# A routed transformer block on one core: softmax division moved behind V, four weight copies moved to ScalarE, residual added in PSUM

## The edit

The softmax weights (exponentials) are transposed and multiplied with V without being divided. VectorE places the inverse sums on a 16-wide diagonal, TensorE multiplies that by a block matrix of ones, ScalarE copies the product out of PSUM, and VectorE multiplies the attended values by it. The embedding's bias for half 0, and the attention output's bias and the residual for both halves, are added by matmuls that accumulate in PSUM; statistics are taken from PSUM and ScalarE copies the rows out. VectorE takes six of half 0's eight query copies (five before), and runs half 1's inverse roots after them instead of ahead. Both halves' transposed weights are copied by ScalarE and spread four and four (five and three before). The first four expert weight copies move from VectorE to ScalarE. The numbers of filler matmuls and some banks change with this. Left out of the diff below are declarations, renamed semaphores and index arithmetic.

```diff
 BUNDLE = B1_AT + FC
 RING = 2 * ROUND
 BIAS_BANKS = (0, 2)
-Q_SHARE = 5
-P_SHARE = (5, 5)
+Q_SHARE = (6, 5)
+P_SHARE = (4, 4)
+SUM_BANKS = (7, 5)
 CONSTS = 12
-ROUTE_BANKS = (7, 2)
+PROJECT_BANKS = (1, 0)
+ROWS_BANKS = (7, 2)
+ROUTE_BANKS = (1, 2)
+EARLY = 4
 TOKEN_AT, FIRST_AT = D, D + 1
 ROW = D + 2
...
         mask16 = sb("mask16", [P, IPG])
+        same = sb("same", [P, P])
+        slots_end = HALVES * TILES * ROW
+        place16 = x_sb[:, slots_end:slots_end + SEQ]
...
@@ -292,27 +303,22 @@
...
             nc.gpsimd.memset(v_two[:], 0.0).then_inc(s_vzero, 1)
-
-            pool.wait_ge(s_rows, 16)
-            for half in range(HALVES):
-
-                pool.wait_ge(s_h, half + 1)
-                hs = slice(half * HG, (half + 1) * HG)
-                nc.gpsimd.tensor_tensor(hbo_sb[:, hs], h_sb[:, hs], rows_sb[:, 2:3].to_broadcast([P, HG, D]),
-                                        ALU.add).then_inc(s_hbo, 1)
             def scatter(half):
...
@@ -333,6 +339,7 @@
             def rows_normalised():
+                pool.wait_ge(s_res, 2)
                 pool.wait_ge(s_roots, 2)
                 for j in range(HG):
...
@@ -370,10 +377,24 @@
                             if c:
                                 pe.wait_ge(s_x0b, 16)
                         last = nc.tensor.matmul(bank[half][:, j * D:(j + 1) * D], patches_sb[:, g, c], wtok_sb[:, c],
-                                                start=(c == 0), stop=(c == KC - 1))
+                                                start=(c == 0 and half == 1),
+                                                stop=(c == KC - 1 and (half == 1 or j == HG - 1)))
                     last.then_inc(s_patch, 1)
                     if g == 0:
                         keep_running(7, 2)
+
+            def biased(to, row):
+
+                nc.tensor.matmul(bank[to][:].rearrange("p (g d) -> p g d", d=D), one_row[:],
+                                 bias_row[:, row:row + 1].to_broadcast([1, HG, D]), start=True, stop=False)
+
+            def bias_and_rows(half):
+
+                pe.wait_ge(s_h, half + 1)
+                to = PROJECT_BANKS[half]
+                biased(to, 2)
+                nc.tensor.matmul(bank[to][:].rearrange("p (g d) -> p g d", d=D), ident[:],
+                                 h_sb[:, half * HG:(half + 1) * HG], start=False, stop=False)
             def keep_running(to, count):
@@ -402,8 +423,8 @@
             def scores(half):
-                pe.wait_ge(s_qbd, Q_SHARE * (half + 1))
-                pe.wait_ge(s_qbda, (HEADS - Q_SHARE) * (half + 1))
+                pe.wait_ge(s_qbd, sum(Q_SHARE[:half + 1]))
+                pe.wait_ge(s_qbda, HEADS * (half + 1) - sum(Q_SHARE[:half + 1]))
                 pe.wait_ge(s_kt, half + 1)
                 for j in range(HG):
                     for w in range(2):
@@ -435,12 +456,19 @@
                                                     start=(w == 0), stop=(w == 1))
                 last.then_inc(s_pv, 1)
+            def spread_sums(half):
+
+                pe.wait_ge(s_inv, half + 1)
+                nc.tensor.matmul(bank[SUM_BANKS[half]][:], same[:], inverse[:, half].rearrange("p i s -> p (i s)"),
+                                 start=True, stop=True).then_inc(s_sums, 1)
+
             def project(half):
                 pe.wait_ge(s_at, half + 1)
                 for j in range(HG):
-                    last = nc.tensor.matmul(bank[(7, 0)[half]][:, j * D:(j + 1) * D], att_t[:, half, j * P:(j + 1) * P],
-                                            wqkvo[:, 3], start=True, stop=True)
+                    last = nc.tensor.matmul(bank[PROJECT_BANKS[half]][:, j * D:(j + 1) * D],
+                                            att_t[:, half, j * P:(j + 1) * P], wqkvo[:, 3],
+                                            start=False, stop=(j == HG - 1))
                 last.then_inc(s_o, 1)
...
@@ -507,7 +535,10 @@
                 r, b = divmod(n, ROUND)
                 if b == 0:
                     pe.wait_ge(s_slt, r + 1)
-                pe.wait_ge(s_wcopy, n + 1)
+                if n < EARLY:
+                    pe.wait_ge(s_wearly, n + 1)
+                else:
+                    pe.wait_ge(s_wcopy, n + 1 - EARLY)
                 if n >= 2:
                     pe.wait_ge(s_gelu, FC * (n - 1))
...
@@ -553,15 +587,19 @@
             score_rows(0)
             project_qk(1)
             centre_router()
-            keep_running(0, 6)
-
-            pe.wait_ge(s_p, 1)
+            pe.wait_ge(s_sub, 1)
+            bias_and_rows(0)
+            keep_running(0, 2)
+
+            pe.wait_ge(s_exp, 1)
             transposes(bank[3], weights_of(0), s_pT)
             project_v(1)
-            keep_running(1, 7)
+            pe.wait_ge(s_kt, HALVES)
+            pe.wait_ge(s_same, 1)
+            spread_sums(0)
+            keep_running(5, 3)
             weighted(0)
-            pe.wait_ge(s_kt, HALVES)
             project(0)
             scores(1)
             router_rows(0)
@@ -570,10 +608,12 @@
             router(0)
             rank(0)
             pe.wait_ge(s_vp, 2)
-            keep_running(0, 14)
-            pe.wait_ge(s_p, 2)
+            bias_and_rows(1)
+            keep_running(3, 10)
+            pe.wait_ge(s_exp, 2)
             transposes(bank[4], weights_of(1), s_pT)
-            keep_running(0, 10)
+            spread_sums(1)
+            keep_running(3, 3)
             weighted(1)
             project(1)
             pe.wait_ge(s_ptc, 2)
...
@@ -609,6 +650,19 @@
             nc.scalar.activation(warm[:], zeros[:, 0:1], ACT.Exp)
             act.wait_ge(s_cols, 16)
             act.wait_ge(s_const, CONSTS)
+
+            def embedded():
+
+                act.wait_ge(s_stats, 1)
+                nc.scalar.activation(h_sb[:, 0:HG], bank[0][:].rearrange("p (g d) -> p g d", d=D),
+                                     ACT.Identity).then_inc(s_h, 1)
+
+            def residual(half):
+
+                act.wait_ge(s_stats, HALVES + half + 1)
+                nc.scalar.activation(h_sb[:, half * HG:(half + 1) * HG],
+                                     bank[PROJECT_BANKS[half]][:].rearrange("p (g d) -> p g d", d=D),
+                                     ACT.Identity).then_inc(s_res, 1)
             def rows_transposed(half):
                 act.wait_ge(s_tr, half + 1)
...
@@ -641,24 +695,24 @@
                 nc.scalar.activation(e_sb[:, half], e_sb[:, half], ACT.Exp, scale=SCALE).then_inc(s_exp, 1)
             def spread_weights(half):
-                if half == 1:
-
-                    act.wait_ge(s_pT, half + 1)
-                    nc.scalar.activation(pt_sb[:, half].rearrange("p a b -> p (a b)"), bank[3 + half][:],
-                                         ACT.Identity).then_inc(s_ptc, 1)
+                act.wait_ge(s_pT, half + 1)
+                nc.scalar.activation(pt_sb[:, half].rearrange("p a b -> p (a b)"), bank[3 + half][:],
+                                     ACT.Identity).then_inc(s_ptc, 1)
                 act.wait_ge(s_ptc, half + 1)
                 for i in range(P_SHARE[half], IPG):
                     nc.scalar.activation(spread_out(half, i), pt_sb[:, half], ACT.Copy,
                                          scale=mask16[:, i:i + 1]).then_inc(s_pbda, 1)
-            def attended(half):
-                act.wait_ge(s_pv, half + 1)
-                nc.scalar.activation(att_t[:, half], bank[5 + half][:], ACT.Identity).then_inc(s_at, 1)
+            def sums_spread(half):
+
+                act.wait_ge(s_sums, half + 1)
+                nc.scalar.activation(inverse[:, half].rearrange("p i s -> p (i s)"), bank[SUM_BANKS[half]][:],
+                                     ACT.Identity).then_inc(s_sumc, 1)
             def to_router(half):
                 act.wait_ge(s_tr, HALVES + half + 1)
-                nc.scalar.activation(hh_t[:, half], bank[1 + half][:], ACT.Identity).then_inc(s_hht, 1)
+                nc.scalar.activation(hh_t[:, half], bank[ROWS_BANKS[half]][:], ACT.Identity).then_inc(s_hht, 1)
             def rows_normalised():
...
@@ -678,6 +732,11 @@
                 act.wait_ge(s_gdiff, half + 1)
                 nc.scalar.activation(th[:, half], gd[:, half], ACT.Tanh, scale=0.5).then_inc(s_th, 1)
+
+            def fetch(n):
+
+                e = act.value_load(tile_row[:, n:n + 1], min_val=0, max_val=EXPERTS - 1)
+                nc.scalar.activation(wbuf[:, n], experts[:, bass.ds(e * BUNDLE, BUNDLE)], ACT.Copy).then_inc(s_wearly, 1)
...
@@ -697,6 +756,7 @@
                     if not (first and b == 0):
                         copy_output(n - 1, 1 - par)
+            embedded()
             rows_transposed(0)
             project_q(0)
             act.wait_ge(s_kzero, 1)
@@ -706,18 +766,27 @@
             rows_transposed(1)
             project_q(1)
             exponentials(0)
+            spread_weights(0)
             project_k(1)
-            spread_weights(0)
+            sums_spread(0)
             spread_q(1)
-            attended(0)
```

(125 more changed lines are left out.)

## The program it belongs to

```python
h = einsum('bnk,dk->bnd', patches(x), W_tok) + b_tok        # k = 768
y = layernorm(h)
q, k, v = y @ Wq + bq, y @ Wk + bk, y @ Wv + bv             # split in 8 heads of 16
weights = softmax(einsum('bhqd,bhkd->bhqk', q, k) / sqrt(128))
att = einsum('bhqk,bhkd->bhqd', weights, v)
h = h + merge_heads(att) @ Wo + bo
x = layernorm(h)                                            # then a second norm with gain and bias
hn = norm(x) * ln_g + ln_b
top, idx = top_k(hn @ w_r.T + b_r, 2); gates = softmax(top)
experts = gelu(hn @ W1[e] + b1[e]) @ W2[e] + b2[e]
out = h + x + sum(gates * experts[idx])
```

## Where the time went without the edit

| what | value |
|---|---|
| time, median of 3 (us) | 138.56 (137.83 to 138.95) |
| profiled execution: time / span (us) | 138.88 / 137.1 |
| busy: TensorE, VectorE, ScalarE, GpSimd | 83%, 58%, 45%, 49% of the span |
| mean granted TensorE clock | 0.956 of full speed |
| queries of half 0 copied (L619) | starts 20.17 us, takes 0.69 |
| maximum of half 0's scores (L811) | starts 27.18 us |
| transposed weights of half 0 (L387), then copied by VectorE (L827) | 31.24 us, 31.94 us |
| statistics of half 0 after attention (L752) | start 39.51 us |
| half 0's first scatter (L324) | starts 48.31 us |
| half 1's last router matmul (L464) | ends about 63.50 us |
| first expert matmul (L515) | starts 66.75 us |
| last expert matmul (L525) | ends about 125.0 us |

### One profiled run, no edit

The page is one execution under the profiler, slowest core; times in us unless marked ns, Lnnn a source line. Parts: engine busy times, 40 slices in busy tenths (PEclk is TensorE's granted clock), DMA queues, the critical chain, the costliest instruction groups (busy, mean ns, idle before and its releaser), DMA issues.

```text
span 137.1 us, 2968 instructions
## 1 busy us (share of the span) xinstructions
PE 113.4 (83%) x1031; PEld 94.1 (69%) x1031; DVE 79.5 (58%) x272; ACT 61.7 (45%) x190; POOL 67.6 (49%) x77
## 2 busy tenths in 40 slices
PE   6989974998694868978699999999999999999100
PEld 2679943745584314654699999999699999998100
DVE  0003889677968778838479946657253546580024
ACT  2200028354816016511366776677267776677000
POOL 7901230000000077984708888877778887845500
PEclk9999999999999777799999999999999999999975
DMA  4999999999700011014601111841101331122052
GB/s 113 315 361 386 280 191 120 233 374 368 257 0 5 0 38 40 24 39 117 196 2 39 44 41 39 229 144 60 57 38 43 118 130 47 54 77 76 38 153 77
DMA packets 18413, 17.01 MB, mean 124 GB/s; under 512 B 3168, under 2 KB 14592, under 8 KB 18400
## 3 DMA queue, kind: packets, MB, share of 16 engines
q1 hardware_dynamic: 15520, 13.20, 35.7%
q0 software_dynamic: 1472, 3.03, 6.1%
q10 hardware_dynamic: 1408, 0.60, 1.6%
HBM read 11.28 MB, written 5.55 MB: 123 GB/s over the span
## 4 chain that ended last, share of the span: by engine, by line
PE 55%; DVE 14%; DMA 11%; POOL 8%; issue 4%; ACT 4%; SPq 1%; DVEq 0%; POOLq 0%; ACTq 0%
PE bank L515 19%; PE bank L525 18%; POOL sorted_x L324 7%; PE bank L372 7%; DMA x_sb<-in_x_t 4%; PE bank L501 3%; DMA x_sb<-sorted_x 2%; DMA v_sb<-pair_y 2%; DMA sorted_x<-n_sb,dest 2%; DMA pair_y<-v_sb,ids 2%; ACT hid L695 2%; DVE spread L831 2%; PE bank L433 1%; PE bank L413 1%; DVE hbo_sb L964 1%
## 5 line engine op out<-in xcount | busy, mean ns | idle before, releaser
L695 ACT ACTIVATE hid<-bank,wbuf 128x128 f32<-128x128 f32 x120 | 34.1, 369 | 20.0 <-PE bank L515 20.0
L324 POOL DMA_INDIRECT sorted_x<-n_sb,dest x16 | 20.6, 1291 | 36.8 <-DVE dest L899 28.5
L353 POOL DMA_INDIRECT pair_y<-v_sb,ids x30 | 32.5, 1083 | 11.4 <-ACT v_sb L685 6.4
L515 PE MATMUL bank<-slots_t,wbuf 128*128 128x128 f32 x240 | 31.9, 277 | 0.8 <-ACT slots_t L674 0.8
L525 PE MATMUL bank<-wbuf,hid 128*128 128x128 f32 x240 | 31.9, 276 | 0.6 <-ACT hid L695 0.6
L931 DVE COPY wbuf<-experts 128x1028 f32 x30 | 21.3, 726 | 16.0 <-PE bank L525 13.3
L515 PEld LDWEIGHTS bank<-slots_t,wbuf 128*128 128x128 f32 x240 | 29.1, 192 | 2.0 <-ACT slots_t L674 1.0
L525 PEld LDWEIGHTS bank<-wbuf,hid 128*128 128x128 f32 x240 | 29.2, 192 | 0.9 <-ACT hid L695 0.9
L381 PE MATMUL bank<-ones 128*128 128x512 bf16 x61 | 19.8, 476 | 1.2 <-POOL ones L279 1.2
L381 PEld LDWEIGHTS bank<-ones 128*128 128x128 bf16 x61 | 6.8, 117 | 8.9 <-issue 5.0
L372 PEld LDWEIGHTS bank<-wtok_sb,x_sb 128*128 128x128 f32 x96 | 11.4, 196 | 1.6 <-DMA x_sb<-in_x_t 1.3
(11 more groups left out here) (131 smaller groups left out, 124.3 us busy)
## 6 DMA issues: line engine op xcount, KB each, us to landing
experts<-in_w SPq DMA_DIRECT2D x16, 256.0 KB, 6.9
x_sb<-in_x_t SPq DMA_DIRECT2D x7, 384.0 KB, 7.0
sorted_x<-zeros SPq DMA_DIRECT2D x2, 975.0 KB, 15.9
x_sb<-sorted_x SPq DMA_DIRECT2D x2, 780.0 KB, 5.2
v_sb<-pair_y SPq DMA_DIRECT2D x6, 128.0 KB, 2.5
pair_y<-v_sb,ids POOLq DMA_INDIRECT x30
x_sb<-sorted_x SPq DMA_DIRECT2D x2, 195.0 KB, 2.7
wtok_sb<-in_w_tok SPq DMA_DIRECT2D x2, 192.0 KB, 3.3
```

The lines of the kernel that those rows point to most:

```text
L324: pool.indirect_dma_start(out=sorted_x[half], out_offset=bass.IndirectOffsetOnAxis(ap=dest[:, half, k, j:j + 1], axis=0), in_=n_sb[:, half ...
L353: pool.indirect_dma_start(out=pair_y[half], out_offset=bass.IndirectOffsetOnAxis(ap=ids[:, half, t:t + 1], axis=0), in_=y_sb[:, half, t], ...
L515: last = nc.tensor.matmul(bank[HID_BANKS[n % 2]][:, c * P:(c + 1) * P], wbuf[:, n % RING, c * P:(c + 1) * P], slots_t[:, r % 2, b * P:(b + ...
L695: nc.scalar.activation(hid[:, par, c], bank[HID_BANKS[par]][:, c * P:(c + 1) * P], ACT.Gelu, bias=wbuf[:, buf * ROUND + b, B1_AT + c:B1_AT ...
```

## Measured

The kernel now needs 4.6% more time.

| | before | after |
|---|---|---|
| time, median (us) | 138.75 (137.83 to 139.91, 4 runs) | 145.16 (144.2 to 147.68, 4 runs) |
| profiled execution: time / span (us) | 138.88 / 137.1 | 145.07 / 143.3 |
| maximum of half 0's scores starts | 27.18 | 29.34 |
| transposed weights of half 0 / matmuls of weights with V start | 31.24 / 34.79 | 34.01 / 40.16 |
| exponentials / transposed weights of half 1 start | 49.52 / 52.03 | 55.00 / 58.33 |

The ratio after to before is 1.0462 (95% interval 1.0367 to 1.0557): 6.4 us slower. The run of 147.68 us was in a slower state and is left out of the ratio. The first expert matmul comes 6.0 us later and the last one ends 6.2 us later (before it ends at 127.4, not at the 125.0 of the table ahead of the prediction), so the loss lies ahead of the experts.

A forecast was written before the change was run, and what follows sets the result against it. Bound by when the slot rows can be transposed ahead of the experts: first scatter about 4 us late less 2.5 gives 1.5, half 1 perhaps 2 late; 1.5 to 2 us lost of 138.6 gives 140.2 us, range 137.0 to 142.2.

The forecast's parts named there:

- half 1's chain, "may end 2 late": Half 1 ahead of the experts: repeats part of half 0's delay, with ScalarE copies of about 1.15 us; perhaps 2 us late.
- 4 us for half 0's first scatter: Half 0, with half 1's scores and the router behind the late attended values: first scatter starts about 4 us late.
- K's copy and the sums: Half 0's attended values: K's copy (0.7) behind four ScalarE products, then sums' matmul (0.9), three fillers (0.65): 3.6 us late.
- the roots and the bias matmuls in half 0: Half 0: half 1's roots (1.8) make the maximum 0.7 us later; two fp32 matmuls, about 0.95 each, end transposes about 1.1 later.
- the two operations of 0.69 us: VectorE's dividing of the weights and separate sum with the residual, 0.69 us each, leave the chain.
- the scatter: GpSimd's scatter of 3.61 us, neighbours about 1.1: 2.5 us back if VectorE's four weight copies beside it were the cause.
- The other side: TensorE and ScalarE absorb new work in gaps, half 0 loses 1 us, 2.5 and 1 us gained: 136.3 us; over 1% faster 0.25.

## Afterwards

### Why the prediction was wrong

**The direction and most terms of half 0 held; the path that sets the end was wrong, and with it the size.** The prediction forecast 140.2 us (137.0 to 142.2); the kernel took 145.16, 6.4 us slower than before instead of 1.6.

**The main cause.** The change put new TensorE work and new waits into the program order ahead of matmuls on the chain, in three places, and stretches of TensorE at half pace made them dearer. Putting three things back (the embedding's bias on VectorE with nine unbroken fillers at the start; half 1's K copied before the softmax weights; two instead of ten fillers ahead of half 1's transposes) and keeping all the rest of the change gives 139.54 us, 1.0035 of the kernel before (0.9997 to 1.0072), where the full change is 1.0462. Those three make 5.9 of the 6.4 us (1.0462 less 1.0035, times 138.75). The rest of the change, undivided weights, residual in PSUM and weight copies on ScalarE, then costs about nothing and gains nothing in sum.

**The term that failed: half 1's chain, "may end 2 late".** The prediction let the slot rows of half 0 set the end and had half 1's chain 2 us late at most. Its router ended 6.85 us late, and the slot rows' transposes stand behind it on TensorE. Half 1's maximum stands behind half 0's placing on VectorE, so all of half 0's delay is handed on (half 1's exponentials start 5.5 us late); the prediction's own 4 us for half 0's first scatter already ruled out 2. TensorE then added 0.8: bias and residual took 3.8 us and ten fillers 4.0, at a granted clock of 0.50 to 0.59, where the prediction had taken 1.9 for such a pair in half 0. The kernel before had half pace at the same place (fourteen fillers took 4.87 us from 45.26 on), but nothing waited for it. With two fillers instead of ten the transposes followed the exponentials at once and the kernel took 143.82 us, ratio 1.0353, about 1.5 us back, though the intervals of the two ratios overlap.

**Missed: the start.** The prediction gave no term to the embedding's bias. The one-row matmul that adds it ran at half pace (2.07 us; 1.12 later in the same execution), and the patches and fillers behind it did so until about 10 us; the long run of 84 patch parts ended 1.75 us late. More fillers in front did not help: with nine, the matmul still took 2.07 us and the kernel 148.79 us. With the 1.75 us added, the forecast 4 us for half 0's first scatter is 5.75; it came 5.5 us late.

**Right: K's copy and the sums.** The prediction had the attended values' matmuls held by K's copy, the sums' matmul and three fillers. In the trace they started 5.37 us late, of which 2.60 arose there (forecast 2.5). With K's copy alone moved ahead of the softmax weights, the kernel took 142.79 us, ratio 1.0306: 2.2 us back.

**Right: the roots and the bias matmuls in half 0.** The prediction had the maximum of half 0's scores 0.7 us late, behind half 1's inverse roots, and the transposed weights 0.4 us more, behind bias and residual. The maximum's delay grew by 0.4 us over that of the start, and the transposed weights' by 0.6 more.

**Not collected: the two operations of 0.69 us.** The prediction let the separate sum with the residual leave the chain. In half 0 the statistics did gain it (4.7 us late, where the attended values' matmuls were 5.4), but the logits then waited 0.71 us for the router's matmuls. In half 1 the rows are copied by ScalarE only after VectorE's statistics, so from the projection's end to the rows' transposes it took 1.7 us instead of 0.9. The undivided weights gain only once the fillers are gone: half 1 went from the end of its exponentials to the matmuls with V in 6.0 us before, in 6.6 with the full change, and in 4.2 with the three pieces put back. No run undid either by itself.

**Right but worth nothing: the scatter.** The prediction gave back 2.5 us to GpSimd. Its 3.61 us scatter (the sixth, not the fifth) did fall to 1.2 when VectorE's weight copies beside it were gone. The Trainium skill, in "SBUF — State Buffer", section "SBUF: two separate sides", says that GpSimd cannot write its descriptors while VectorE runs an fp32 copy inside SBUF. The traces agree for this scatter, 3.61 us beside four such copies and at most 1.22 for all eight of half 0 without; but not each scatter beside a copy is longer (before, the one at 73.11 us overlaps two and takes 1.01). ScalarE's copies did not lengthen it: with the three pieces put back, two of them (57.63 to 59.62 us) ran beside scatters of 0.96 us. The prediction set these 2.5 us against half 0's delay. But the path that set the end was half 1's, which the scatter is not on: even with the three pieces put back, the slot load starts 1.5 us earlier than before and TensorE takes the rows up 0.4 us earlier.

**Pieces do not add until the wait is gone.** Alone the three gave 0.7 (the start), 2.2 and 1.5 us by their ratios, 4.4 in sum; together they gave 5.9. With the start alone put back the kernel took 144.81 us (1.0414): half 0's transposed weights came 1.78 us earlier, but the matmuls with V only 0.30, since TensorE, idle 2.96 us for K, came back at a granted clock of 0.55. The Trainium skill, in "TensorE: Matmul & The Clock Gate", section "What's actually happening", puts it so: "the default state is throttled, and activity releases the throttle." This trace agrees. Why the same wait cost no clock in the changed kernel (sums' matmul 1.12 us) and did in three others (2.07 to 2.08 us: nine fillers first, two fillers in half 1, and the start as before) is open. So the trace of the changed kernel was spared about 1.5 us there, as far as the runs show by luck.

**The other side.** The prediction's sum for a faster kernel (1 lost, 2.5 and 1 gained, of 138.6) gives 136.1, not 136.3 us; nothing hangs on it.

**Open.** Bias and residual on TensorE, and the new order of the query copies, were not undone by themselves. No run put a full-height matmul where the one-row matmul of the start stands, so that its single row is what kept the pace low is argued and not shown. The last scatter of half 0 was followed by the slot load after 3.6 us instead of 2.4 in the changed kernel, 2.3 with the three pieces back; not explained, and not on the path there, though with two fillers alone TensorE waited 0.42 us for these rows.

### What to carry to other kernels

Before moving work to an engine that looks idle, list what stands behind it in that engine's program order and which of it is on the chain; a copy put one place later (K's, 2.2 us) or ten fillers kept behind two new matmuls (about 1.5 us) cost more than the operation that was saved (0.69 us). Carry a delay through every chain that hangs on it before crediting a gain on one of them: the later of the two halves decided here. When a matmul is put among the first ones of a kernel, compare the durations of those behind it with rows at either pace. Take away waits of some microseconds on TensorE before judging anything else.

### What the runs showed of the hardware

- A matmul with one partition of weights and data takes the time of a full one (1.12 us over 512 fp32 columns, as the 128-row matmul beside it takes 1.12 or 1.13).
- In the opening stretch, behind nine fillers in 4.02 us, the one-row matmul ran at half pace (2.07 us), and full-height work behind it stayed at half pace for about 4.4 us more. Without it, the patches behind the same nine fillers took 1.01 us for the first six parts instead of 1.65. In all five traces with that matmul, the next six parts took 1.49 us; in all three without it, 0.83 to 0.91.
- The granted clock reads 1.00 in the window from 4.5 to 10 us of the changed kernel, while every record in it has the half-pace duration. There the durations tell the pace, not that column.
- After an idle wait of 2.96 us TensorE came back once at full pace (1.12 us, the changed kernel) and in three other kernels at half (2.07 to 2.08 us) for the same matmul.
- In all eight traces TensorE ran at half pace soon after half 0's placing matmuls, for which it had stood idle 2.23 us (before: fourteen fillers in 4.87 us; after: the residual's matmul in 2.07).
